# Fourier tower on one core: the next mix's weights in 50 parts by SyncE, VectorE's turn of the pixels one pass later

## The chip, the cores and the metric

One core of a Trainium2 chip runs the whole program in one launch. The metric is the device time in microseconds. Before: 1946.18 us, the median of three runs (1942.17 to 1950.77). One execution was profiled; it took 1942.57 us and its span in the trace is 1940.8 us.

## The reference, cut to what matters

64 images of 64x64 pixels with 3 channels go through a token tower, then attention and a mixture of experts. Only the tower is touched by the change:

```python
x = coords @ fc0_w + fc0_b                       # the lift, 3 -> 32 channels
for sw, cw, cb in (four layers):
    x1 = irfft2(einsum(rfft2(x)[:, :, :20, :20], sw))   # 20x20 modes, 32x32 weights for each
    x2 = einsum('bchw,oc->bohw', x, cw) + cb            # 1x1 convolution
    x = gelu(x1 + x2)
x = gelu(x @ fc1_w + fc1_b) @ fc2_w + fc2_b             # 32 -> 64 -> 1
```

## The kernel before, in words

All of it is float32. Every engine has its own instruction stream; they meet at counting semaphores (`after(eng, s, n)` waits until counter `s` has passed `n`).

**The lift stage.** Images come in 16 quads of 4. For each quad TensorE does `spectrum_h` (L289, transform along the height), VectorE turns the result (L579), TensorE does `spectrum_w` (L296), VectorE keeps it (L587), and TensorE does `lift` (L308), which reads `lift_sb` (97 rows of 640 numbers). ScalarE (L492) and VectorE (L598) then put the spectrum into `spec`. SyncE loads the quads `x_a` into two buffers; it first issues the whole transform table `consts` (696 columns), then quad 0, then `lift_sb`, then quad 1. ScalarE first issues eight loads of constants (L488), and after each of the first ten quads one tenth of `mixw`, the mix weights of layer 0 (L495: 128 rows of 5120 bytes).

**A layer.** `mix` (L338) multiplies 100 groups of modes for all 64 images at once: 3200 matmuls over the four layers. VectorE and ScalarE alternate in copying the result to `mixed`. `mixw` is 128 x 100 x 128 numbers, 6.55 MB, and there is one buffer of it: when the last matmul of `mix` is done, ScalarE issues ten loads of 640 KB for the next layer (L509). The next `mix` waits for them by `ld_mix`. Then comes a loop over the 64 images, written by hand as two peeled passes, a loop with two or four passes a turn, and two peeled passes. Pass `i` on each engine, in its order, with `v` the image's number over all layers:

- TensorE: `inverse_h(v)` (L391), `inverse_w(v+1)` (L354, reads `tt`), `forward_w(v-2)` (L415), `convolve(v+1)` (L369 in layer 0, L380 later, reads `x_in`), `forward_h(v-1)` (L405, reads `x_turned`).
- ScalarE: `gelu(v)` (L514, writes `b_buf`), `keep_spec(v-2)` (L519), and in layers 0 to 2 the store of the image to DRAM (L535, 512 KB).
- VectorE: `turn_y(v-2)` (L634), `turn_u(v+1)` (L617), `turn_x(v)` (L625, turns `b_buf` into `x_turned` for `forward_h(v)` of the next pass).
- SyncE: `load_tt(i+3)` (L210, two DMAs from `mixed` of 60 and 40 KB; their outermost dimension is 2, of 20 runs each, to 40 rows of `tt`), `load_x(i+3)` (L216 64 KB in layer 0; L219 512 KB in layers 1 and 2, the image stored in the layer before).

`tt`, `x_in` and `b_buf` have two buffers each. `load_tt` waits for `inverse_w` two images earlier, `load_x` for `convolve`, `gelu` for the store two images earlier. In layer 3 the pass has `fc1` and `fc2` in place of the forward transforms and no weights are loaded. DMAs of SyncE are in one queue (q1), those of ScalarE in another (q10); both use the same 16 DMA engines. After the tower come attention and experts, where VectorE, TensorE and GpSimd take turns; nothing there is changed.

## Time and profile before

| what | us |
|---|---|
| median of three runs | 1946.18 |
| the profiled execution | 1942.57 |
| its span | 1940.8 |
| lift stage, until the first matmul of mix 0 | 0 to 75.0 |
| mix of layers 0, 1, 2, 3 starts at | 75.0, 443.9, 797.5, 1152.2 |
| attention and experts | from about 1540 |
| PE busy | 1688.2 (87%) |
| DVE, ACT, POOL busy | 1135.2, 698.4, 90.9 |

Busy time of TensorE is modelled from the pipelined matmuls, so a share near one says that it had work, not that it ran at its peak. Idle time of an engine matters only where another engine waits for it. PEclk is the granted clock of TensorE as a share of 2.4 GHz, so 0.50 is 1.2 GHz. The DMA share is the mean over 16 DMA engines: 0.06 is one engine alone, 0.12 two.

### The profile page before, as it was taken

How to read it: one execution, taken by the hardware profiler on the slowest of the kernel's cores; microseconds unless marked ns; L12 is line 12 of the kernel's file. 1: busy time of each engine (PE TensorE's matmuls, PEld its weight loads, DVE VectorE, ACT ScalarE, POOL GpSimd, SP SyncE). 2: the span in 40 equal slices, each digit the busy share in tenths (PEclk: the TensorE clock that was granted, in tenths of full speed). 3: DMA queues.
4: the chain of work that ended last, by engine and by line, in shares of the span. 5: the costliest groups of instructions: out<-in, count | busy, mean ns of one | idle time of the engine just before them, and what ended most of it. 6: DMA issues, size and time to landing. Idle time of an engine off the chain costs nothing. (4 is left out here: it accounts for less than half of the span.)

```text
span 1940.8 us, 99229 instructions
## 1 busy us (share of the span) xinstructions
PE 1688.2 (87%) x44176; PEld 996.7 (51%) x44176; DVE 1135.2 (58%) x1907; ACT 698.4 (36%) x903; POOL 90.9 (5%) x76
## 2 busy tenths in 40 slices
PE   6969999987799999859999988999999468686767
PEld 4846666665455555635555555333334143545343
DVE  4437777772588888438888853333333346464645
ACT  1313333321233333213333324555555334343433
POOL 0000000000000000000000000000000104040404
PEclk9879999997899999879999989999999759595959
DMA  5154444443577777267777732333333200000000
GB/s 175 58 212 140 140 140 140 142 155 138 200 250 253 250 249 256 81 244 248 254 250 254 250 143 98 120 119 120 120 123 123 66 1 5 7 5 5 4 1 5
DMA packets 106293, 269.16 MB, mean 139 GB/s; under 512 B 19198, under 2 KB 50623, under 8 KB 106080
## 3 DMA queue, kind: packets, MB, share of 16 engines
q1 hardware_dynamic: 71712, 140.36, 21.3%
q10 hardware_dynamic: 34496, 127.57, 18.8%
q8 instruction: 66, 1.08, 0.2%
q14 instruction: 19, 0.16, 0.0%
HBM read 138.91 MB, written 102.76 MB: 125 GB/s over the span
## 5 line engine op out<-in xcount | busy, mean ns | idle before, releaser
L617 DVE STREAM_TRANSPOSE u_sb<-ps 128x1024 f32<-128x1024 f32 x256 | 320.1, 1251 | 291.8 <-PE ps L354 291.8
L514 ACT ACTIVATE b_buf<-ps 128x1024 f32<-128x1024 f32 x256 | 261.6, 1022 | 606.2 <-PE ps L391 603.2
L391 PEld LDWEIGHTS ps<-consts,u_sb 64*64 64x64 f32 x16384 | 272.1, 136 | 123.0 <-issue 123.0
L634 DVE STREAM_TRANSPOSE y_sb<-ps 128x512 f32<-128x512 f32 x384 | 252.4, 695 | 101.2 <-PE ps L405 98.6
L391 PE MATMUL ps<-consts,u_sb 64*64 64x64 f32 x16384 | 298.1, 222 | 9.9 <-DVE u_sb L617 6.6
L354 PE MATMUL ps<-tt,consts 64*64 64x256 f32 (+1 forms) x2048 | 222.2, 453 | 50.8 <-DMA tt<-mixed 47.0
L625 DVE STREAM_TRANSPOSE x_turned_g<-b_buf 128x512 f32<-128x512 f32 x384 | 242.6, 670 | 2.5 <-ACT b_buf L514 2.5
L405 PE MATMUL ps<-x_turned_g,consts 32*64 32x256 f32 x6144 | 223.3, 395 | 6.5 <-issue 6.5
L380 PE MATMUL ps<-x_in,conv_sb 64*64 64x512 f32 x1536 | 211.1, 617 | 4.1 <-DVE mixed L606 2.7
L405 PEld LDWEIGHTS ps<-x_turned_g,consts 32*64 32x64 f32 x6144 | 116.6, 134 | 132.7 <-issue 113.9
L415 PEld LDWEIGHTS ps<-consts,y_sb 128*32 128x32 f32 x7680 | 90.7, 113 | 127.1 <-DVE y_sb L634 120.2
L426 PE MATMUL ps<-b_buf,fc_sb 64*64 64x512 f32 x1024 | 139.9, 608 | 2.6 <-issue 2.6
L519 ACT ACTIVATE spec<-ps 128x200 f32 (+1 forms) x192 | 100.6, 524 | 112.9 <-PE ps L415 112.7
L415 PE MATMUL ps<-consts,y_sb 128*32 128x40 f32 x7680 | 114.7, 207 | 15.2 <-DVE y_sb L634 9.8
L641 DVE TENSOR_SCALAR y_sb<-ps,fc2b_sb 128x512 f32<-128x512 f32 x64 | 48.0, 751 | 104.3 <-PE ps L435 104.3
L1012 ACT ACTIVATE relu<-bank,b_sb 128x512 f32<-128x512 f32 x128 | 81.7, 684 | 64.0 <-PE bank L923 63.9
L369 PE MATMUL ps<-x_in,comb 64*64 64x64 f32 x4096 | 91.7, 226 | 14.5 <-PE ps L369 10.8
L338 PE MATMUL ps<-mixw,spec 128*32 128x128 f32 x3200 | 95.4, 285 | 3.1 <-issue 2.3
L338 PEld LDWEIGHTS ps<-mixw,spec 128*32 128x32 f32 x3200 | 94.4, 116 | 3.7 <-issue 3.7
L541 ACT ACTIVATE spec<-ps,fc1b_sb 128x1024 f32<-128x1024 f32 x64 | 71.3, 1113 | 69.6 <-PE ps L426 69.6
L541 ACT ACTIVATE x_turned_g<-ps,fc1b_sb 128x1024 f32<-128x1024 f32 x64 | 71.2, 1113 | 68.2 <-PE ps L426 68.2
L823 POOL TENSOR_TENSOR z_sb<-z_sb,weighed 128x512 f32<-128x512 f32 x64 | 81.7, 1277 | 295.1 <-DVE weighed L1195 294.5
(142 smaller groups left out, 1350.2 us busy)
## 6 DMA issues: line engine op xcount, KB each, us to landing
x_pixels<-b_buf ACTq DMA_DIRECT2D x192, 512.0 KB, 5.8
x_in<-x_pixels SPq DMA_DIRECT2D x192, 512.0 KB
mixw<-in_mix_w ACTq DMA_DIRECT2D x40, 640.0 KB, 9.0
tt<-mixed SPq DMA_DIRECT2D x256, 60.0 KB
tt<-mixed SPq DMA_DIRECT2D x256, 40.0 KB
x_in<-in_x_cols SPq DMA_DIRECT2D x64, 64.0 KB
x_a<-in_x_rows SPq DMA_DIRECT2D x16, 192.0 KB, 3.8
h_tokens<-y_sb SPq DMA_DIRECT2D x128, 8.0 KB
```

The costliest lines, as they stand in the source:

```text
L338: last = mm(ps[j * 32:(j + 1) * 32, bank, n * 128:(n + 1) * 128], spec[:, mode, j // 2, j % 2 * 32:(j % 2 + 1) * 32], mixw[:, mode, :], st ...
L354: last = mm(u_ps[cols, k, 0:n], inv_w[parity][rows, cols], tt[u][rows, 0:n], start=True, stop=True, skip_group_check=True)
L380: last = mm(x_ps[y * 64:(y + 1) * 64, x, :], conv_sb[x * 64:(x + 1) * 64, layer, :], x_in[u][x * 64:(x + 1) * 64, y * 512:(y + 1) * 512], ...
L391: last = mm(x_ps[x * 64:(x + 1) * 64, y, t * 64:(t + 1) * 64], u_sb[y * 64:(y + 1) * 64, t * 128 + x * 64:t * 128 + (x + 1) * 64], inv_h[y ...
L405: last = mm(y_ps[q][y * 64:(y + 1) * 64, :], fwd_h[hh][q * 32:(q + 1) * 32, :], src, start=hh == 0, stop=hh == 1, skip_group_check=True)
L415: last = mm(s_ps[j * 32:(j + 1) * 32, k * 40:(k + 1) * 40], y_sb[:, k * 128 + j * 32:k * 128 + (j + 1) * 32], fwd_w[parity], start=True, s ...
L426: last = mm(g_ps[y * F1F:(y + 1) * F1F, x, :], fc1_sb[x * 64:(x + 1) * 64, k, :], b_buf[u][x * 64:(x + 1) * 64, y * 512:(y + 1) * 512], st ...
L514: act.activation(b_buf[u][:, :], x_f, ACT.Gelu).then_inc(act_b, 1)
L541: act.activation(g_sb[u][:, 2 * k:2 * k + 2, :].rearrange("p a b -> p (a b)"), g_f, ACT.Gelu, bias=fc1b_sb[:, :]).then_inc(act_g, 1)
L617: dve.transpose(u_sb[:, :].rearrange("p (x o b) -> p o x b", o=C, b=2), u_ps.rearrange("p k (n o q) -> p o (k n) q", o=C, q=4)).then_inc(d ...
L625: last = dve.transpose(x_turned[u][:, half].rearrange("p (k c t b) -> p t k c b", k=2, c=16, t=8), b_buf[u][:, half].rearrange("p (t k c b ...
L634: last = dve.transpose(y_sb[:, :].rearrange("p (k c q) -> p c k q", c=C, q=4)[:, n * 16:(n + 1) * 16], ps[:, 2 + 4 * n:4 + 4 * n, 0:256].r ...
```

## The change

Four things are changed.

1. The weights of the next layer's mix are issued by SyncE in 50 parts of 128 KB (128 rows of 1024 bytes), one at the end of SyncE's passes 4 to 53 of layers 0, 1 and 2 (`load_mix`). ScalarE's ten loads at the end of each mix are gone. Layer 0's own weights still come from ScalarE in ten loads in the lift stage.
2. `lift_sb` and its source are 128 rows in place of 97. TensorE still reads 97.
3. The first loads are in another order: quad 0, 168 columns of `consts` that the lift stage needs, quad 1, `lift_sb`. The other 528 columns and ScalarE's eight constants, nine loads in all, are issued by ScalarE after its eleventh quad. The columns of `consts` are reordered for that.
4. VectorE's `turn_x` is one pass later and stands between `turn_y` and `turn_u`: the pass is `turn_y(v-2)`, `turn_x(v-1)`, `turn_u(v+1)`.

```diff
@@ -124,15 +124,15 @@
         fc2b_sb = sb("fc2b_sb", [128, 1])
         first_sb = sb("first_sb", [128, 128])
         fc0_sb = sb("fc0_sb", [128, 4, 128])
-        lift_sb = sb("lift_sb", [97, KHH * 128])
+        lift_sb = sb("lift_sb", [128, KHH * 128])
         x_a = [sb(f"x_a{u}", [128, Q * 96]) for u in range(2)]
         yx_sb = [sb(f"yx_sb{u}", [128, Q * 96]) for u in range(2)]
         sx_sb = [sb(f"sx_sb{u}", [97, Q * 40]) for u in range(2)]
         table = sb("table", [128, 1])
 
-        fwd_pair, fwd_h, inv_h = consts[:, 0:128], [consts[:, 128:192], consts[:, 192:256]], consts[:, 256:320]
-        inv_w = [consts[:, 320:448], consts[:, 448:576]]
-        fwd_plain, fwd_w = consts[:, 576:616], [consts[:, 616:656], consts[:, 656:696]]
+        fwd_pair, fwd_plain = consts[:, 0:128], consts[:, 128:168]
+        fwd_h, inv_h = [consts[:, 168:232], consts[:, 232:296]], consts[:, 296:360]
+        inv_w, fwd_w = [consts[:, 360:488], consts[:, 488:616]], [consts[:, 616:656], consts[:, 656:696]]
 
         ps = ctx.enter_context(nc.psum_tensor("ps", [128, 8, 512], f32))
         x_ps, g_ps, u_ps, t_ps = ps[:, 0:2], ps[:, 2:4], ps[:, 4:6], ps[:, 6:8]
...
@@ -175,7 +175,7 @@
             eng.wait_ge(s, n + 1)
 
         block = ctx.enter_context(nc.Block())
-        NCONST = 8
+        NCONST = 9
         FIRST, LAST = 0, LAYERS - 1
 
         def image_loop(eng, body, unroll):
...
@@ -193,14 +193,14 @@
 
         @block.sync
         def _(sp):
-            sp.dma_start(consts[:, :], dft).then_inc(ld_dft, 16)
             sp.dma_start(x_a[0][:, :], x_rows[0]).then_inc(ld_a[0], 16)
+            sp.dma_start(consts[:, 0:168], dft[:, 0:168]).then_inc(ld_dft, 16)
+            sp.dma_start(x_a[1][:, :], x_rows[1]).then_inc(ld_a[1], 16)
             sp.dma_start(lift_sb[:, :], fc0_spec).then_inc(ld_lift, 16)
             for s in counted:
                 sp.sem_inc(s, 1)
-            for q in range(1, QUADS):
-                if q >= 2:
-                    sp.wait_ge(pe_yx, q - 1)
+            for q in range(2, QUADS):
+                sp.wait_ge(pe_yx, q - 1)
                 sp.dma_start(x_a[q % 2][:, :], x_rows[q]).then_inc(ld_a[q % 2], 16)
             for u in range(2):
                 sp.dma_start(x_in[u][:, 0:128], x_cols[u]).then_inc(ld_x[u], 16)
...
@@ -220,6 +220,11 @@
                     elif layer < LAST:
                         after(sp, st_x[u], (layer * (GI // 2) + 1) * 16)
                         sp.dma_start(x_in[u][:, :], x_dram[u]).then_inc(ld_x[u], 16)
+
+                def load_mix(c):
+                    after(sp, pe_mix, (layer + 1) * (MIXS // 4))
+                    sp.dma_start(mixw[:, 2 * c:2 * c + 2, :].rearrange("p m o -> p (m o)"),
+                                 mix_w[(layer + 1) * (MIXS // WCH) + 2 * c // WCH][:, 2 * c % WCH * 128:(2 * c % WCH + 2) * 128]).then_inc(ld_mix, 16)
 
                 after(sp, dve_mix, layer * 13 + 5)
                 after(sp, act_mix, layer * 12 + 5)
...
@@ -246,6 +251,8 @@
                     if i + 1 < GI:
                         after(sp, pe_c, v + 2)
                         load_x(i + 3)
+                    if layer < LAST and 4 <= i < 4 + MIXS // 2:
+                        load_mix(i - 4)
                     if layer == LAST:
                         if i > 1:
                             store_h(i - 2)
...
@@ -305,7 +312,7 @@
                 else:
                     pe.wait_ge(ld_lift, 16)
                 for k in range(KHH):
-                    last = mm(t_ps[:, k // 3, k % 3 * 160:(k % 3 + 1) * 160], lift_sb[:, k * 128:(k + 1) * 128], sx_sb[q % 2][:, :],
+                    last = mm(t_ps[:, k // 3, k % 3 * 160:(k % 3 + 1) * 160], lift_sb[0:97, k * 128:(k + 1) * 128], sx_sb[q % 2][:, :],
                               start=True, stop=True, skip_group_check=True)
                 last.then_inc(pe_lift, 1)
 
...
@@ -322,7 +329,7 @@
             first_weights()
 
             def mix(layer):
-                pe.wait_ge(ld_mix, (layer + 1) * 16 * (MIXS // WCH))
+                pe.wait_ge(ld_mix, 16 * (MIXS // WCH + layer * (MIXS // 2)))
                 if layer == FIRST:
                     pe.wait_ge(act_comb, 1)
                 else:
...
@@ -482,17 +489,17 @@
 
         @block.scalar
         def _(act):
-            for dst, src in ((conv_sb[:, :, :], conv_w), (convb_raw[:, :], conv_b.to_broadcast([64, LAYERS * 128])), (fc1_sb[:, :, :], fc1_w),
-                             (fc1b_sb[:, :], fc1_b), (fc2_sb[:, :], fc2_w), (fc2b_sb[:, :], fc2_b.to_broadcast([128, 1])),
-                             (first_sb[:, :], first_w), (fc0_sb[:, :, :], fc0_w)):
-                act.dma_start(dst, src).then_inc(ld_const, 16)
-
             for q in range(QUADS):
                 act.wait_ge(pe_lift, q + 1)
                 act.activation(spec[:, 3 * MODES:5 * MODES, :, q * Q:(q + 1) * Q].rearrange("p (a k) r i -> p a i (k r)", a=2),
                                t_ps[:, 1, 0:320].rearrange("p (a i m) -> p a i m", a=2, i=Q), ACT.Copy).then_inc(act_lift, 1)
                 if q < MIXS // WCH:
                     act.dma_start(mixw[:, q * WCH:(q + 1) * WCH, :].rearrange("p m o -> p (m o)"), mix_w[q]).then_inc(ld_mix, 16)
+                if q == MIXS // WCH:
+                    for dst, src in ((consts[:, 168:696], dft[:, 168:696]), (conv_sb[:, :, :], conv_w), (convb_raw[:, :], conv_b.to_broadcast([64, LAYERS * 128])), (fc1_sb[:, :, :], fc1_w),
+                                     (fc1b_sb[:, :], fc1_b), (fc2_sb[:, :], fc2_w), (fc2b_sb[:, :], fc2_b.to_broadcast([128, 1])),
+                                     (first_sb[:, :], first_w), (fc0_sb[:, :, :], fc0_w)):
+                        act.dma_start(dst, src).then_inc(ld_const, 16)
             act.wait_ge(pe_comb, 1)
             act.activation(comb[:, :], t_ps[:, 0, :], ACT.Copy).then_inc(act_comb, 1)
             act.wait_ge(ld_const, 16 * NCONST)
...
@@ -503,11 +510,6 @@
                     after(act, pe_mix, layer * (MIXS // 4) + k + 1)
                     act.activation(mixed_rows(k), ps[:, MIX_BANKS[k % 6], :].rearrange("p (k c) -> p k c", k=4),
                                    ACT.Copy).then_inc(act_mix, 1)
-                if layer < LAST:
-                    after(act, pe_mix, (layer + 1) * (MIXS // 4))
-                    for c in range(MIXS // WCH):
-                        act.dma_start(mixw[:, c * WCH:(c + 1) * WCH, :].rearrange("p m o -> p (m o)"),
-                                      mix_w[(layer + 1) * (MIXS // WCH) + c]).then_inc(ld_mix, 16)
 
             def gelu(v, u):
                 after(act, pe_x, v + 1)
...
@@ -649,9 +651,10 @@
                     v = v0 + i
                     if not at(i, 0, 1):
                         turn_y(v - 2)
+                    if not at(i, 0):
+                        turn_x(v - 1, 1 - u)
                     if not at(i, GI - 1):
                         turn_u(v + 1)
-                    turn_x(v, u)
 
                 def last_pass(i, half, u):
                     v = v0 + i
...
@@ -663,6 +666,7 @@
                 if layer < LAST:
                     image_loop(dve, layer_pass, UNROLL[layer])
                     turn_y(v0 + GI - 2)
+                    turn_x(v0 + GI - 1, 1)
                     turn_y(v0 + GI - 1)
                 else:
                     image_loop(dve, last_pass, UNROLL[layer])
...
@@ -1267,7 +1271,7 @@
                 fc0[m, :, p, t, :, row:row + 3] = a[tok + "fc0_w"].T[:, None]
                 fc0[m, :, p, t, :, 48] = a[tok + "fc0_b"][:, None]
 
-    fc0s = _np.zeros((97, KHH, C, 4), f)
+    fc0s = _np.zeros((128, KHH, C, 4), f)
     for kh in range(MODES):
         fc0s[3 * kh:3 * kh + 3, kh // 4, :, kh % 4] = a[tok + "fc0_w"]
     fc0s[96, 0, :, 0] = a[tok + "fc0_b"]
```

## Rows read from the trace of the kernel before

**Rows 1.** The head of the page.
```profile
span 1940.8 us, 99229 instructions
```

**Rows 2.** Timeline, lift stage: start, length, engine, line, operation, idle before it, releaser.
```profile
4.31 0.51 ACTq L488 DMA_DIRECT2D fc_sb<-in_fc_w  x1
5.73 1.62 PE L289 MATMUL ps<-x_a,consts 128*128 128x384 f32 x2 [5.73 <-DMA x_a<-in_x_rows]
17.55 1.65 PE L289 MATMUL ps<-x_a,consts 128*128 128x384 f32 x2 [10.21 <-DMA x_a<-in_x_rows]
...
22.62 3.04 PE L308 MATMUL ps<-sx_sb,lift_sb 97*128 97x160 f32 x10
...
43.58 0.91 ACT L492 ACTIVATE spec<-ps 128x320 f32<-128x320 f32 x1 [1.99 <-PE ps L308]
```

**Rows 3.** Busy time by window: length, PE, PEld, DVE, ACT, POOL, PEclk, DMA, GB/s.
```profile
12.00:16.00 4.00, 0.00 (x0) 0.00 (x0) 0.00 (x0) 0.00 (x0) 0.00 (x0) 1.00 0.06 25
...
472.00:482.00 10.00, 2.85 (x56) 1.67 (x60) 1.25 (x1) 0.00 (x0) 0.00 (x0) 0.50 1.02 399
...
494.80:497.80 3.00, 3.00 (x24) 1.04 (x27) 1.67 (x2) 0.00 (x0) 0.00 (x0) 0.50 0.16 56
...
537.00:781.00 244.00, 242.13 (x8094) 134.60 (x8089) 199.39 (x267) 82.94 (x107) 0.00 (x0) 1.00 0.73 252
```

**Rows 4.** Timeline, the head of layer 0's image loop.
```profile
99.47 0.69 PE L369 MATMUL ps<-x_in,comb 64*64 64x64 f32 x32 [0.90 <-DVE mixed L606]
...
107.76 1.54 PE L354 MATMUL ps<-tt,consts 64*64 64x384 f32 x8 [6.72 <-DMA tt<-mixed]
...
131.71 1.25 DVE L617 STREAM_TRANSPOSE u_sb<-ps 128x1024 f32<-128x1024 f32 x1 [0.34 <-PE ps L354]
```

**Rows 5.** Timeline, TensorE at the head of layer 3, and VectorE there.
```profile
1177.34 1.09 PE L380 MATMUL ps<-x_in,conv_sb 64*64 64x512 f32 x8 [0.90 <-DVE mixed L606]
...
1181.03 1.25 DVE L617 STREAM_TRANSPOSE u_sb<-ps 128x1024 f32<-128x1024 f32 x1 [3.84 <-PE ps L354]
...
1187.58 1.25 DVE L617 STREAM_TRANSPOSE u_sb<-ps 128x1024 f32<-128x1024 f32 x1 [2.04 <-PE ps L354]
```

**Rows 6.** Timeline, TensorE in the first 46 us of layer 1's images.
```profile
468.27 1.09 PE L380 MATMUL ps<-x_in,conv_sb 64*64 64x512 f32 x8 [0.90 <-DVE mixed L606]
477.69 1.55 PE L354 MATMUL ps<-tt,consts 64*64 64x384 f32 x8 [8.33 <-DMA tt<-mixed]
...
513.27 0.34 PE L391 MATMUL ps<-consts,u_sb 64*64 64x64 f32 x5 [3.22 <-issue]
```

**Rows 7.** VectorE's L617 between 480 and 800 us: durations min/median/max, first to last start.
```profile
L617 DVE STREAM_TRANSPOSE u_sb<-ps x64: 1249/1251/1252, 479.3 to 781.0; 128x1024 f32<-128x1024 f32 x64
```

**Rows 8.** Timeline, TensorE's L354 in three early and two later passes of layer 1.
```profile
528.25 0.82 PE L354 MATMUL ps<-tt,consts 64*64 64x384 f32 x8
...
532.67 0.81 PE L354 MATMUL ps<-tt,consts 64*64 64x384 f32 x8
...
537.43 0.86 PE L354 MATMUL ps<-tt,consts 64*64 64x384 f32 x8 [0.16 <-DMA tt<-mixed]
...
606.09 0.86 PE L354 MATMUL ps<-tt,consts 64*64 64x384 f32 x8
...
610.67 0.86 PE L354 MATMUL ps<-tt,consts 64*64 64x384 f32 x8
```

**Rows 9.** DMA busy tenths in 40 slices: layer 1, 600 to 618.3 us.
```profile
DMA  9998994115999899511599989831169998982115
```

**Rows 10.** The same strip for layer 0, 394 to 412.3 us.
```profile
DMA  9953210013998521100159983210001999622100
```

**Rows 11.** Timeline, VectorE in one pass of layer 1.
```profile
605.07 1.32 DVE L634 STREAM_TRANSPOSE y_sb<-ps 128x512 f32<-128x512 f32 x2 [0.19 <-PE ps L405]
607.02 1.25 DVE L617 STREAM_TRANSPOSE u_sb<-ps 128x1024 f32<-128x1024 f32 x1 [0.63 <-PE ps L354]
608.20 1.26 DVE L625 STREAM_TRANSPOSE x_turned_g<-b_buf 128x512 f32<-128x512 f32 x2
```

More of the change, by code:

```diff
@@ L76, in dft_constants @@
     fwd_plain = fw_of.reshape(2, WL, 2, 2 * MODES).transpose(0, 2, 1, 3).reshape(128, 2 * MODES)
-    parts = [fh_pair.reshape(128, 128), np.concatenate([fh_halves] * 4), np.concatenate([ih] * 2), *inv, fwd_plain, *fwd]
+    parts = [fh_pair.reshape(128, 128), fwd_plain, np.concatenate([fh_halves] * 4), np.concatenate([ih] * 2), *inv, *fwd]
     return (np.concatenate(parts, 1) * 0.125).astype(np.float32)
@@ L1296 @@
         "conv_w": conv.reshape(128, LAYERS, 64), "conv_b": convb.reshape(1, LAYERS * 128), "first_w": first.reshape(128, 128),
-        "fc0_w": fc0.reshape(128, 4, 128), "fc0_spec": fc0s.reshape(97, KHH * 128),
+        "fc0_w": fc0.reshape(128, 4, 128), "fc0_spec": fc0s.reshape(128, KHH * 128),
         "fc1_w": fc1.reshape(128, 2, F1F), "fc1_b": fc1b, "fc2_w": fc2.reshape(128, C),
```

## The prediction, made before the result

> **What bounds the kernel now.** I went by the profiled execution (1942.57 us, span 1940.8 [rows 1], so 1.8 us lie outside the span) and looked first at busy time by window, then at timelines where TensorE stood idle, then at the DMA strips. Three places matter.
>
> In the lift stage TensorE does quad 0 at 5.73 us and then stands until 17.55 us, waiting for the load of quad 1 [rows 2]. From 12 to 16 us the DMA share is 0.06 at 25 GB/s, one of sixteen engines alone [rows 3]. The only large load then in flight is `lift_sb` with 97 rows, issued ahead of quad 1. One engine carries all of it, and quad 1's share on that engine comes behind.
>
> At the head of layer 0 the `convolve` starts at 99.47 us and the first `inverse_w` at 107.76, after 6.72 us of wait for `tt`; the fourth image's `turn_u` starts at 131.71 [rows 4]. Layer 1 shows the same with 8.33 us of wait [rows 6]. In layer 3, where no weights are loaded, the first `turn_u` follows the `convolve` by 1181.03 - 1177.34 = 3.7 us and two more take 1187.58 - 1181.03 = 6.6 us [rows 5]. In between, ScalarE's ten weight loads keep all sixteen DMA engines full: share 1.02 at 399 GB/s, 25 GB/s an engine [rows 3]. So `tt` queues behind 6.55 MB. TensorE's clock was granted at 0.50 there, the 1.2 GHz level [rows 3].
>
> The third place decides the change. In layer 1 the passes first come every 532.67 - 528.25 = 4.42 us, but later every 610.67 - 606.09 = 4.58 us [rows 8]. The PE column is nearly full in both and doesn't tell them apart. At 537.43 the `inverse_w` waited 0.16 us for `tt`, and that is just where 4.42 turns into 4.58 [rows 8]. The DMA strip of four later passes never falls to 0; its lowest digit is 1, that is about two engines of sixteen always busy [rows 9]. In layer 0 the strip does reach 0 between passes [rows 10]. When `tt` loads run alone the share is 0.16 at 56 GB/s, about two engines at 28 [rows 3]. I read this so: `tt` goes through two engines only, and in layers 1 and 2 these two are the bound although the mean share is 0.73 [rows 3]. Their work in a pass, from these rates: the image load and the image store give each engine 64 KB, at 25 GB/s 2.6 us; `tt` is 100 KB over two engines, at 25 to 28 GB/s 2.0 to 1.8 us. Together 4.4 to 4.7, and 4.58 is measured.
>
> **The change part by part.**
>
> *Start.* With 128 rows `lift_sb` should spread over all engines, as the other 128-row loads do (399 GB/s over sixteen, [rows 3]). `spectrum_h` of quad 1 can then follow quad 0's at 5.73 + 1.62 = 7.35 us in place of 17.55: 10.2 us. Quad 0 itself may start sooner, since 84 KB of table must land in place of 348 (264 KB less at 399 GB/s is 0.7 us): 0 to 2. Quad 2 is only asked for when quad 0 is done, which can cost 0 to 1.3. I take 11, with 9 and 12.2 as ends; `lift(0)` would start near 11.6 in place of 22.62 [rows 2].
>
> ScalarE's nine issues after quad 10 cost it 0.51 us each, 4.6 us, where it now waits 1.99 us before its next activation [rows 2]. It comes 2.6 us late once, and TensorE's `lift` of two quads later waits for it. Some 0.6 us of slack may take a part: cost 2, between 1.5 and 2.6. The loads have over 10 us until they are needed. Their absence from the first microseconds is in the 11. Start in all: 9 us gained (6.4 to 10.7).
>
> *Layer 0.* Before, `convolve` to the fourth `turn_u` takes 131.71 - 99.47 = 32.2 us [rows 4]. Without the weights: 3.7 + 6.6 as in layer 3 [rows 5], and one nearly full pass of 4.4. That is 14.7: 17.5 us gained (15 to 19), low clock included, since layer 3's rows are at the high level. The later parts cost nothing here: the two engines have a store (32 KB, 1.3 us), `tt` (2.0), 4 KB of pixels (0.2) and a part (8 KB, 0.3), 3.8 us in passes of some 4.9, and the strip has room [rows 10]. The loads wait for nothing but TensorE's finished mix. On SyncE's queue a part stands behind `load_x` and ahead of the next `load_tt`, which has two passes until it is needed.
>
> *Layers 1 and 2.* Here nothing hides the parts. A part gives each engine 8 KB, at 25 GB/s 0.33 us; 50 parts are 16.4 us on the two bounding engines. The ten old loads were 400 KB an engine, also 16.4 us at the same rate. So the work is only moved, and passes with a part should come every 4.58 + 0.33 = 4.91 us. What can be gained is the time in which the two engines had nothing to do. From the `convolve` at 468.27 [rows 6] to the last `turn_u` at 781.0 [rows 7] are 312.7 us. Their work in it: 64 passes of 4.58, 293.1, less two image loads that landed before, one that isn't needed yet and two stores that come after (5 of 1.3 us), plus 16.4 and some 2 for the first landing and the last step: 305. So 7.7 us were idle. They lie between the stalled head and 537 us, where TensorE was the bound at 4.42 and once stood 3.22 us at 513.27 with nothing to wait for but its own instructions [rows 6]. With parts spread out the two engines are full from about the fourth pass; I leave 1.2 us idle and take 6.5 us a layer, 13 for both. Ends: the price of a part. The lowest is 8 KB at 28 GB/s, 0.29 us (2 us more a layer). The highest is the stage's mean rate, 128 KB at 252 GB/s [rows 3], 0.52 us, which takes 9.5 us a layer and turns it into -3. I take 0.33, as the full-load row is the nearest.
>
> A rule of the Trainium skill speaks against this part. DMA: Bandwidth & Descriptors, section Bandwidth, says to batch DMAs to 1 MiB or more, with a table that has 64 KB in 0.95 us and 1 MB in 6.15; by it a 128 KB part would be about 1.3 us, my estimate from that table, and 50 of them 65 us a layer in place of 16. The rows above have 28 GB/s an engine for the smallest loads of this kernel, so I don't put it in the sum; it is a rival below.
>
> *VectorE's order.* `turn_y`, `turn_x`, `turn_u` take 1.32, 1.26 and 1.25 us [rows 11], 3.8 in a pass of 4.42 or more. `turn_y` starts when `forward_h` of the pass before ends. In the new order `turn_u` would end about 4.1 us into TensorE's pass, and `inverse_h` of the next needs it at 4.42 at the earliest: 0.3 of slack in TensorE-bound passes, 0.5 to 0.8 in the others. `turn_x` ends at 2.9, before `forward_h` at about 3.3. `gelu` needs `b_buf` free one image later and gets it. I cost it at nothing; if a semaphore's delay ate the slack, 0.1 us in 64 passes of layer 0 would be 6 us, and if it frees TensorE somewhere the gain is as small. At a layer's end one more turn stands before the last `turn_y`, in a wait for TensorE.
>
> **Sum.** 9 + 17.5 + 13 = 39.5 us from 1942.57 is 1903.1. The runs' median is 3.6 us above the profiled one, and I allow one of them: 1904.
>
> **The rivals.**
>
> *Free parts.* If the two engines aren't the bound and 4.58 comes from something else, the parts are hidden and each of layers 1 and 2 gains its whole head: 3.7 + 6.6 + 61 x 4.58 + 4.8 for the stall at 513 is 294.5 against 312.7, 18 each. 9 + 17.5 + 36 gives 1880. Against it: the wait at 537.43 and the strip.
>
> *Dear parts.* At 0.52 us the layers lose 3 each: 9 + 17.5 - 6 gives 1922. Short rows and a third stream speak for it.
>
> *Slower.* A part holds each of the two engines for a time that its size doesn't explain, such as a completion that isn't overlapped. The place is the bounding pair in layers 1 and 2, 100 parts. The change turns slower from (39.5 / 100) + 0.33 = 0.73 us a part; at 1.0 us it is 1904 + 67 = 1971. For it: parts this small from DRAM at this load stand nowhere in the trace. Against it: the `tt` loads, smaller still, keep 28 GB/s an engine. The Trainium skill's batching rule above is of this kind; with its 1.3 us the time would be about 2001.
>
> *The clock.* Passes of 4.91 us with 4.42 of TensorE work leave 0.5 us gaps. If the grant fell to 0.50 in them, as it did in the stalled head [rows 3], the gain of layers 1 and 2 would be gone and more. With the grant 1.00 from 537 to 781 us at gaps of 0.16 I give it little, and put it with the slower case.
>
> **How the numbers follow.** Forecast (1890 to 1915) 0.60; free parts 0.12; dear parts 0.17; slower 0.06; the start or the order of VectorE missing by 10 us or more while the rest holds 0.05. The range 1882 to 1924 leaves out most of the free case's lower half and the slower one. A measurement of this kernel can tell about 0.5%, 10 us, from no change. All cases but the slower one end below 1936: faster 0.91, same 0.03, slower 0.06.
>
> **What would show it.** Quad 1's `spectrum_h` near 7 us; a gap of 2 us in the lift stage at quad 11 or 12; the first `tt` wait of layer 0 below 2 us and the clock 1.00 there; passes of layers 1 and 2 near 4.9 us from about the fifth to the 53rd, then 4.58, with TensorE waiting for `tt`, and layer 0 at its old pace. Passes at 4.58 with parts in them would make me wrong on the bound, at 5.1 or more on the price; a `turn_u` as the releaser of `inverse_h` would make me wrong on VectorE's order.

## The result: 0.96% faster, about half of what was forecast

The changed kernel takes 1926.56 us, the median of 8 runs (1917.47 to 1932.36), against 1945.63 us for the kernel before (8 runs, 1939.62 to 1951.39). The ratio is 0.9904, with a 95% interval of 0.9885 to 0.9923: faster by 1.0%. The forecast was 1904 with a range of 1882 to 1924, so the sign is right, the gain of 19 us is a little under half of the 39.5 us of the sum, and the time lies outside the range. The profiled execution took 1920.78 us, its span is 1919.0 us.

The two spans differ by 1940.8 - 1919.0 = 21.8 us. Split at the first `convolve` and the last `turn_u` of each layer, the difference is:

| stretch | before | after | gained | forecast |
|---|---|---|---|---|
| start to the `convolve` of layer 0 | 99.5 | 85.0 | 14.4 | 9 |
| layer 0, `convolve` to the last `turn_u` | 326.4 | 318.1 | 8.3 | 17.5 |
| from there to layer 1's `convolve` | 42.4 | 42.5 | -0.1 | 0 |
| layer 1, the same stretch | 312.8 | 314.3 | -1.5 | 6.5 |
| from there to layer 2's | 41.4 | 40.7 | 0.7 | 0 |
| layer 2, the same stretch | 313.0 | 314.3 | -1.3 | 6.5 |
| the rest | 805.3 | 804.1 | 1.2 | 0 |

The start gave more than forecast, the three loops over the images 5.5 us in all where 30.5 were forecast. First the start. These are rows of the timeline of the changed kernel's lift stage (start, length, engine, line, operation, idle before it and releaser), which answer to [rows 2]:

```profile
3.44 3.16 PE L296 MATMUL ps<-x_a,consts 128*128 128x384 f32 x4 [3.44 <-DMA consts<-in_dft]
...
9.39 1.63 PE L315 MATMUL ps<-sx_sb,lift_sb 97*128 97x160 f32 x10
...
44.50 0.70 ACT L494 ACTIVATE spec<-ps 128x320 f32<-128x320 f32 x1 [3.63 <-issue]
45.35 1.60 PE L315 MATMUL ps<-sx_sb,lift_sb 97*128 97x160 f32 x10 [1.31 <-ACT spec L494]
```

Both quads' `spectrum_h` now stand in one row at 3.44 us (four matmuls), the wait of 10.21 us is gone, and `lift(0)` is at 9.39 in place of 22.62. ScalarE is busy with its issues for 3.63 us once, and TensorE waits 1.31 us for it.

The same view at the heads of layer 0 and of layer 1, TensorE's rows, which answer to [rows 4] and [rows 6]:

```profile
85.04 0.69 PE L376 MATMUL ps<-x_in,comb 64*64 64x64 f32 x32 [0.91 <-DVE mixed L608]
...
87.81 0.86 PE L361 MATMUL ps<-tt,consts 64*64 64x384 f32 x8 [1.21 <-DMA tt<-mixed]
...
102.66 0.38 PE L422 MATMUL ps<-consts,y_sb 128*32 128x40 f32 x18 [0.70 <-issue]
...
109.16 0.98 PE L398 MATMUL ps<-consts,u_sb 64*64 64x64 f32 x51 [3.21 <-issue]
...
113.10 0.34 PE L376 MATMUL ps<-x_in,comb 64*64 64x64 f32 x7 [1.14 <-issue]
...
116.14 1.88 PE L398 MATMUL ps<-consts,u_sb 64*64 64x64 f32 x64
...
445.62 1.09 PE L387 MATMUL ps<-x_in,conv_sb 64*64 64x512 f32 x8 [0.90 <-DVE mixed L608]
...
448.38 1.13 PE L361 MATMUL ps<-tt,consts 64*64 64x384 f32 x8 [1.67 <-DMA tt<-mixed]
...
475.09 0.33 PE L398 MATMUL ps<-consts,u_sb 64*64 64x64 f32 x5 [3.74 <-issue]
```

The waits for `tt` fell from 6.72 and 8.33 us to 1.21 and 1.67. What is new in layer 0 are the rows that wait for "issue", that is, for nothing that the profile shows; such a wait is called a stall below. In the row at 116.14 the 64 matmuls of `inverse_h` take 1.88 us, at the full clock 1.16. Layer 1 had such a stall before [rows 6] and still has it, at the same matmul group (the last five of an `inverse_h`).

The windows of the changed kernel, with the columns of [rows 3], show the clock after the stalls of layer 0, around that of layer 1, and in the long part of layer 1:

```profile
109.00:113.00 4.00, 2.76 (x126) 1.96 (x126) 1.25 (x1) 1.54 (x2) 0.00 (x0) 1.00 0.10 33
113.00:117.00 4.00, 3.73 (x103) 2.57 (x107) 0.63 (x1) 0.00 (x0) 0.00 (x0) 0.67 0.42 149
...
470.00:475.00 5.00, 1.35 (x75) 1.01 (x60) 2.50 (x4) 0.00 (x0) 0.00 (x0) 1.00 0.59 198
475.00:480.00 5.00, 4.91 (x93) 2.05 (x92) 1.25 (x1) 1.54 (x2) 0.00 (x0) 0.66 0.35 129
...
500.00:740.00 240.00, 225.06 (x7448) 124.71 (x7440) 176.98 (x245) 75.44 (x98) 0.00 (x0) 1.00 0.73 259
```

A granted clock of 0.66 in a window is partly the level 1.00 (2.4 GHz) and partly 0.50 (1.2 GHz). These two stalls are thus paid again in slow matmuls right behind them. In the last row TensorE is busy 94% of the time, against 99% before in [rows 3]: it now waits in each pass.

VectorE's `turn_u` in layers 0 and 1 (durations min/median/max, first to last start), of which the second answers to [rows 7]:

```profile
L619 DVE STREAM_TRANSPOSE u_sb<-ps x64: 1206/1208/1252, 88.7 to 403.1; 128x1024 f32<-128x1024 f32 x64
...
L619 DVE STREAM_TRANSPOSE u_sb<-ps x64: 1207/1209/1252, 449.6 to 759.9; 128x1024 f32<-128x1024 f32 x64
```

From the starts of these 64 transposes the pace of the passes can be read. In layer 0 the time from `convolve` to the fourth `turn_u` is 17.5 us in place of 32.2, but the next two take 16.3 in place of 10.6. In layer 1 it is 17.2 in place of 32.6; the next three take 19.9 in place of 19.5; the remaining 57 take 277.2 in place of 260.7. The passes with a part come every 4.92 us, the last five every 4.56, against 4.58 before [rows 8].

### The profile page after: what moved, and what is told of

Read it like the earlier page. It is cut to its first block and busy times, and to the rows that moved or that the text cites. A ratio compares the mean times of both kernels' runs of the same rounds, so it can differ in the third digit from the quotient of the medians.

```text
span 1919.0 us, 99350 instructions
## 1 busy us (share of the span) xinstructions
PE 1686.9 (88%) x44176; PEld 991.9 (52%) x44176; DVE 1113.2 (58%) x1907; ACT 699.2 (36%) x903; POOL 91.1 (5%) x76
## 3 DMA queue, kind: packets, MB, share of 16 engines
q8 instruction: 66, 1.08, 0.2%
## 5 line engine op out<-in xcount | busy, mean ns | idle before, releaser
L619 DVE STREAM_TRANSPOSE u_sb<-ps 128x1024 f32<-128x1024 f32 x256 | 312.7, 1222 | 152.8 <-PE ps L361 152.8
L422 PE MATMUL ps<-consts,y_sb 128*32 128x40 f32 x7680 | 114.9, 207 | 14.8 <-DVE y_sb L636 9.7
```

The source lines that it names most:

```text
L422: last = mm(s_ps[j * 32:(j + 1) * 32, k * 40:(k + 1) * 40], y_sb[:, k * 128 + j * 32:k * 128 + (j + 1) * 32], fwd_w[parity], start=True, s ...
L619: dve.transpose(u_sb[:, :].rearrange("p (x o b) -> p o x b", o=C, b=2), u_ps.rearrange("p k (n o q) -> p o (k n) q", o=C, q=4)).then_inc(d ...
```

## The experiments

The theory after the result had three parts; the recorded expectations below use the letters A and B anew, each for its own run. (A) The head gains were real, but were partly handed on to a stall in which TensorE waits for its own instructions. (B) In layers 1 and 2 two DMA engines are the bound, and a part costs 0.34 us there. (C) `tt` binds because each of its loads goes to two engines only. Rivals were VectorE's new order, a price of a part by its number and not by its bytes, a queue effect of SyncE, and a pace that has nothing to do with the two engines.

### One part of the change at a time

`start_only` is the kernel before with points 2 and 3 of the change, `parts_only` with point 1, `dve_only` with point 4. `after_dveold` is the changed kernel without point 4.

> The kernel before with the new lift stage alone (padded lift_sb, first loads reordered, constants after quad 10). Theory A (each part acts by itself): the 14 us that the changed trace shows at layer 0's first convolve come back whole, about 1931; the heads of the layers stay as before, first turn_u of layer 0 some 10 us after the convolve. Theory B (a shorter lift stage is partly given back at layer 0's head, because TensorE's instructions arrive late): gain of 8 or less, about 1937, with a new stall in layer 0's first passes.

> The kernel before with the weights in 50 parts by SyncE alone. Theory A (the head gains are eaten by TensorE's stalls for instructions and by 4.93 us passes): layer 0 gains 8, layers 1 and 2 lose 1 to 2 each, total about 1940 with the stalls of 3 us in layer 0's fourth pass and 4 us in layer 1's fifth. Theory B (the changed order of VectorE causes the stalls): none of these stalls here and about 1925 or less.

> The kernel before with turn_x one pass later alone. Theory A: no effect, within 2 us of before. Theory B (the order costs TensorE something): slower by 5 us or more, with layer 0's passes longer than 4.89 us or new idle time before inverse_h.

> The changed kernel with VectorE's old order. Theory A: the same time as the changed kernel, 1921 to 1931, and the same stalls. Theory B (the new order did harm): 5 us or more below the changed kernel. A third view (the new order helps at late data, since turn_x doesn't stand behind a late turn_u): 3 us or more above it.

| kernel | median us | runs | ratio to before | 95% interval |
|---|---|---|---|---|
| `start_only` | 1926.74 | 4 | 0.9916 | 0.9884 to 0.9947 |
| `parts_only` | 1936.61 | 10 | 0.9970 | 0.9952 to 0.9989 |
| `dve_only` | 1944.39 | 10 | 1.0012 | 0.9991 to 1.0032 |
| `after_dveold` | 1929.33 | 5 | 0.9905 | 0.9873 to 0.9938 |

The order of VectorE is worth nothing that can be measured, alone or within the change. The start alone gives 16 us, nearly the whole gain. The parts alone give 0.3%, some 6 us. Together that is 1.14% against the 0.96% measured, and the intervals overlap. In the profiled execution of `parts_only` layer 0 gains 9.6 us and layers 1 and 2 lose 7.1 and 0.9 us; 1 to 2 each had been expected, and layer 1's passes of 5.01 us are the reason.

`start_only` keeps the `tt` wait and has no long stall for instructions in layer 0. `parts_only` has the wait removed, and there the stall appears at the very same matmul group (51 of an `inverse_h`), 14 us later in time because its start is the old one. `dve_only`, which still has the wait, has it too. Their rows in the timelines:

```profile
123.35 1.65 PE L398 MATMUL ps<-consts,u_sb 64*64 64x64 f32 x51 [3.21 <-issue]
```

```profile
137.31 0.98 PE L391 MATMUL ps<-consts,u_sb 64*64 64x64 f32 x51 [2.40 <-issue]
```

So in layer 0 the stall is tied to a place in the code, not to anything in the lift stage. Without the old weight loads it is always there: 2.39 to 3.49 us in all 13 traces, each time ahead of the twelfth of the 64 matmuls of the fourth image's `inverse_h`. With them, and so with the wait for `tt`, it is absent in the kernel before, 0.21 us in `start_only` and 0.22 in `before_tt10`, but 2.40 in `dve_only`. That the wait for `tt` gave the instructions time to arrive is therefore likely but not shown. In the kernel before there were two such waits, of 6.72 us [rows 4] and of 5.58:

```profile
124.50 1.54 PE L354 MATMUL ps<-tt,consts 64*64 64x384 f32 x8 [5.58 <-DMA tt<-mixed]
```

No load of instructions starts in the first, and one, at 119.0 us, in the second.

### Is it the instructions? Shorter loops

TensorE's loop holds two passes a turn in layer 0 and four in layers 1 to 3, behind two peeled passes. A pass of layer 1 is 152 matmuls and as many weight loads, 304 instructions, so the first 6 passes run through code for the first time. With two passes a turn in layers 1 and 2 it is the first 4.

```diff
-UNROLL = (2, 4, 4, 4)
+UNROLL = (2, 2, 2, 4)
```

> The changed kernel with two passes a turn in the loops of layers 1 and 2 in place of four, so that only passes 2 and 3 are run for the first time inside the loop. Theory A (the 3.7 us stall in layer 1's fifth pass is TensorE waiting for instructions it hasn't run before): the stall in passes 4 and 5 of layers 1 and 2 goes or moves to pass 3 and shrinks, 3 to 5 us saved in each layer, layer 0 unchanged, about 1918. Theory B (the stall comes from data or the DMA load): it stays where it is, and the time is 1921 to 1931.

Measured: 1916.61 us (4 runs), ratio to before 0.9854 (0.9824 to 0.9884); the changed kernel is at 0.9904. In the timeline of layer 1 the stall of 3.74 us has become

```profile
472.08 0.47 PE L422 MATMUL ps<-consts,y_sb 128*32 128x40 f32 x26 [0.32 <-issue]
```

and the six steps from the first `turn_u` to the seventh take 28.0 and 28.7 us in layers 1 and 2, in place of 33.2 and 33.8, some 5 us less in each. The other traces bear this out. In the five kernels with two passes a turn these six steps take 27.3 to 28.7 us in all ten layers; in the eight with four passes a turn and no old weight loads they take 31.9 to 35.1 us in 15 of 16 layers, and 27.6 in one (layer 1 of `after_20parts`, whose longest stall is 1.64 us). So four passes a turn bring the stall nearly always, not always. From the first to the last `turn_u` less of it is left: 307.5 and 307.9 us in place of 310.3 and 310.4, since the later passes are held by their transfers. The profiled executions thus show 5.3 us in the two layers, and the medians 10; the two intervals just fail to touch (0.9884 and 0.9885), so the direction holds and the size is open.

The instruction loads themselves are in the trace, as a DMA queue of their own. Its row for 88 to 118 us of the changed kernel (packets, MB, share of 16 engines):

```profile
q8 instruction: 6, 0.10, 1.4%
```

Between 125 and 400 us, where the loop of layer 0 only repeats, there is no such row. So 832 instructions, the two passes of layer 0's loop, run again without being loaded again. At the heads a load starts every 3.3 to 7.3 us, and every long stall ends a little over 2 us after one has started: loads at 107.0 and 472.7 us in the changed kernel, stalls that end at 109.16 and 475.09. The traces of all 17 kernels have 61 stalls of 1 us or more in the first 60 us of the image loops of layers 0 to 2, and 59 of them end 2.1 to 3.2 us after a load has started (the other two 1.6 and 3.5), although the loads there are at least 3.3 us apart and 5.4 in the median. So these stalls end with the arrival of instructions. What makes the load itself start late, in some cases only after TensorE has stopped, the traces don't show. The Trainium skill, Runtime: NRT & Kernel Launch, section Instruction fetch mechanics, has instructions come in blocks of 16 KB, 256 of them, fetched ahead and mostly hidden, and advises full unrolling where possible. The size agrees (1.08 MB in 66 loads), but the hiding doesn't hold here: a pass of layer 0 is 416 instructions in 4.9 us, 85 a microsecond, and 256 every 3.3 us are 78. And less unrolling was not slower but faster.

The other direction, for layer 0:

```diff
-UNROLL = (2, 4, 4, 4)
+UNROLL = (4, 4, 4, 4)
```

> The changed kernel with four passes a turn in layer 0 in place of two. Theory A (the stalls are TensorE waiting for instructions it runs for the first time): passes 4 and 5 of layer 0 are first-run code now too and cost some 2 to 4 us more, the seventh image's turn_u comes later against the first than the 35.6 us of the changed kernel, the steady passes stay at 4.89 or a little less; layer 0 3 us longer. Theory B (the stall belongs to the start of the loop, whatever its length): layer 0 within 1 us of 314.4.

One execution: 1923.77 us. Three more instruction loads came, between 116 and 131 us, and layer 0 took 315.6 us from its first to its last `turn_u`, against 314.4. That is 1.2 us of loss. Theory A had expected 3 us and a later seventh `turn_u`; that one comes 35.6 us after the first in both kernels, and the loss lies behind it, where a stall of 0.94 us (at 126.64) is new. The direction is that of theory A, but 1.2 us is no more than such a head differs between executions (below), so for layer 0 the length of the loop decides nothing.

### What a part costs

`after_noparts` loads no weights for layers 1 to 3; their mixes use layer 0's, so what it computes is not the reference's.

```diff
-                    if layer < LAST and 4 <= i < 4 + MIXS // 2:
-                        load_mix(i - 4)
...
-                pe.wait_ge(ld_mix, 16 * (MIXS // WCH + layer * (MIXS // 2)))
+                pe.wait_ge(ld_mix, 16 * (MIXS // WCH))
```

> The changed kernel without any load of the weights of layers 1 to 3, whose mixes use layer 0's weights. Theory A: passes of layers 1 and 2 come at 4.58 all through (0.34 less), 17 us saved in each, while the stalls at the heads of layers 0 to 2 stay, about 1890. Theory B (parts cost little, the stalls come with them): passes hardly change, the head stalls go.

One execution: 1889.12 us. Behind the heads the passes of layers 1 and 2 come every 4.579 us, the old pace. The 64 `turn_u` of layers 1 and 2 span 295.5 and 292.6 us against 310.3 and 310.4 with the parts: 15 and 18 us for 50 parts. A pass with a part takes 4.923, so a part costs 0.34 us. The stalls for instructions stay (4.03 us in layer 1), so the parts don't cause them.

`after_20parts` loads the same bytes in 20 parts of 320 KB, in every third pass from pass 4.

```diff
-                    sp.dma_start(mixw[:, 2 * c:2 * c + 2, :].rearrange("p m o -> p (m o)"),
-                                 mix_w[(layer + 1) * (MIXS // WCH) + 2 * c // WCH][:, 2 * c % WCH * 128:(2 * c % WCH + 2) * 128]).then_inc(ld_mix, 16)
+                    sp.dma_start(mixw[:, 5 * c:5 * c + 5, :].rearrange("p m o -> p (m o)"),
+                                 mix_w[(layer + 1) * (MIXS // WCH) + 5 * c // WCH][:, 5 * c % WCH * 128:(5 * c % WCH + 5) * 128]).then_inc(ld_mix, 16)
...
-                    if layer < LAST and 4 <= i < 4 + MIXS // 2:
-                        load_mix(i - 4)
+                    if layer < LAST and i in range(4, 64, 3) and (i - 4) // 3 < 20:
+                        load_mix((i - 4) // 3)
...
-                pe.wait_ge(ld_mix, 16 * (MIXS // WCH + layer * (MIXS // 2)))
+                pe.wait_ge(ld_mix, 16 * (MIXS // WCH + layer * (MIXS // 5)))
```

> The changed kernel with the next weights in 20 parts of 320 KB (128 rows of 2560 bytes), one in every third pass. Theory A (a part costs by its bytes on the two busy DMA engines): the mean pass stays at 4.92 us, layers 1 and 2 within 2 us of 310.3. Theory B (a part costs by its number, 0.34 us each): 30 parts fewer save 10 us in each layer.

One execution: 1911.37 us. The mean pass is 4.845 us; over the 4.579 of passes without parts that is 0.266 a pass, 3 x 0.266 = 0.80 us for 320 KB. Each engine gets 20 KB of it, 25 GB/s; of the small part it gets 8 KB in 0.34 us, 24 GB/s. The price goes by bytes, within what one execution can tell; by number, at 0.34 us each, the mean pass would have been 4.69. The time is 9.4 us below that of the changed kernel's profiled execution, which is more than the price explains (20 x 0.80 is 16.0, 50 x 0.34 is 17.0 us a layer), and layers 1 and 2, expected within 2 us of 310.3, span 302.9 and 307.6 us. The heads explain most of it. In layer 1 the first six steps take 27.6 us in place of 33.2, because the long stall isn't there; the 57 later ones take 275.2 in place of 277.2. In layer 2 the two are 32.2 for 33.8 and 275.4 for 276.6. Layer 0, where nothing that binds was changed, spans 311.4 us against 314.4, since the step behind the stall took 5.75 us in place of 7.94. Layer 0's head differs by up to 3 us between executions: its first six steps take 32.6 to 35.6 us in seven traces in which nothing of TensorE's loop or of `tt` was changed there.

### Are the two engines the bound?

The loads of `tt` have an outermost dimension of 2, of 20 runs each. `after_tt10` and `before_tt10` cut each of them in two with an outermost dimension of 20; `after_ev10` cuts only the larger, of 60 KB, and leaves the one of 40 KB. The cut is

```diff
-                    sp.dma_start(tt[i % 2][rows:rows + 2 * MODES, 0:n],
-                                 mixed[i:i + GI + 1:GI, :, part, :].rearrange("r k a c -> r k (a c)")).then_inc(ld_tt[i % 2], 16)
+                    for r in range(2):
+                        sp.dma_start(tt[i % 2][rows + r * MODES:rows + (r + 1) * MODES, 0:n],
+                                     mixed[i + r * GI:i + r * GI + 1, :, part, :].rearrange("r k a c -> r k (a c)")).then_inc(ld_tt[i % 2], 16)
...
-                pe.wait_ge(ld_tt[u], loads * 32)
+                pe.wait_ge(ld_tt[u], loads * 64)
```

with `loads * 48` and the old form kept for n == 256 in `after_ev10`.

> The changed kernel with each tt load cut in two, one per row of mixed, so that its outermost dimension is 20 and no longer 2. Theory A (two DMA engines that carry all of tt bound the passes of layers 1 and 2): tt spreads over more engines, the passes with a part fall from 4.92 to 4.42 us, TensorE's own pace, in both layers 1 and 2; 25 us saved in each, about 1880. Theory B (the parts cost by their number or by the mean load): passes stay at 4.9, and SyncE's two more issues a pass may add to it.

> The kernel before with tt cut the same way. Theory A: passes of layers 1 and 2 fall from 4.58 to 4.42, 9 us saved in each layer, about 1925. Theory B: 4.58 stays and the time is that of before.

> The changed kernel with only the 60 KB tt load cut in two, so that SyncE issues three tt loads a pass and not four. Cutting both gave TensorE passes of 4.89 us bound by SyncE, which issued without a pause. Theory A (two DMA engines were the bound, SyncE's issue time was the next one): each of the two engines is left with 2.5 + 0.24 + 0.85 + 0.34 = 3.9 us a pass and SyncE with about 3.3, so passes with a part fall to 4.42 and 25 us are saved in each of layers 1 and 2, about 1880. Theory B (contention on all sixteen engines, or three issues are already too many for SyncE): passes stay above 4.7, less than 10 us saved in each.

| kernel | median us | runs | ratio to before | 95% interval | mean of the last 57 passes of layers 1, 2 |
|---|---|---|---|---|---|
| `after_tt10` | 1928.37 | 6 | 0.9917 | 0.9891 to 0.9944 | 4.78, 4.81 |
| `before_tt10` | 1935.58 | 4 | 0.9942 | 0.9920 to 0.9965 | 4.64, 4.72 |
| `after_ev10` | 1872.23 | 4 | 0.9630 | 0.9596 to 0.9663 | 4.43, 4.43 |

The changed kernel has 4.86 and 4.85 in the last column, the kernel before 4.57 and 4.58. The simple remedy of theory C failed: cutting both loads gains nothing on the changed kernel, where about 1880 us had been expected. On the kernel before it gains 0.6%, and not by the way expected: the passes got longer, and in the profiled execution, the slowest of the four, the `convolve` to the fourth `turn_u` takes 27.3, 22.0 and 24.6 us in place of 32.2, 32.6 and 33.0. The timelines say why the passes gain nothing. In `after_tt10`, rows of SyncE's queue and TensorE:

```profile
599.65 3.35 SPq L211 DMA_DIRECT2D tt<-mixed  x4
...
603.11 0.42 SPq L220 DMA_DIRECT2D x_in<-x_pixels  x1
...
603.57 0.62 SPq L227 DMA_DIRECT2D mixw<-in_mix_w  x1
...
604.23 3.68 SPq L211 DMA_DIRECT2D tt<-mixed  x4
604.90 1.09 PE L388 MATMUL ps<-x_in,conv_sb 64*64 64x512 f32 x8 [1.84 <-DMA x_in<-x_pixels]
```

The four issues take SyncE 3.35 and 3.68 us. With the image and the part it issues for 4.4 to 4.7 us in a pass, and TensorE waits for `x_in`, which stands behind `tt` in the queue. Over 41 passes of layer 1 SyncE issues for 182 of 198 us in `after_tt10`, 79 of 202 in the changed kernel. The median pass of `after_tt10` is 4.51 us; single passes of up to 8.3 lift the mean, and among the issues of 164 `tt` pieces 21 take over 1.2 us. So the two DMA engines no longer hold the pass, and SyncE does, now and then. In the changed kernel an uncut load's issue is 0.51 us (at 599.62). In `after_ev10` SyncE and TensorE show

```profile
599.80 0.82 PE L366 MATMUL ps<-tt,consts 64*64 64x384 f32 x8
...
600.69 1.52 SPq L215 DMA_DIRECT2D tt<-mixed  x2
...
602.26 1.47 SPq L211 DMA_DIRECT2D tt<-mixed  x1
...
604.23 0.81 PE L366 MATMUL ps<-tt,consts 64*64 64x384 f32 x8
```

The two pieces of the cut load are 1.52 us, the uncut one behind them 1.47, so 3.0 in all, and `inverse_w` comes every 4.43 us without a wait: TensorE is the bound again, with a part in the pass. SyncE is close behind, with issues for 163 of 182 us over the same 41 passes. The strips of the DMA share in tenths over 600 to 618.3 us, first the changed kernel's, which answers to [rows 9],

```profile
DMA  1199999994113999989951159989998111799999
```

then that of `after_ev10`:

```profile
DMA  2999999965389999996439998889756899779996
```

Runs of ones, two engines alone, have all but gone, and the passes with a part are shorter by 0.48 us although the bytes are the same. So it is shown that the two engines were the bound: unload them, and the pace falls to TensorE's. The rival that the pace has nothing to do with them is out. The Trainium skill, DMA: Bandwidth & Descriptors, section Why a DMA increments its semaphore by 16 and not by 1, has a DMA use the largest number of engines up to 16 that divides the slowest dimension of both patterns. By it 97 rows go to one engine, the old `tt` loads to two, and the cut ones to ten. The trace agrees for the first two (shares of 0.06 and 0.16, [rows 3]) and the pace of `after_ev10` with the third.

### Put together

`combo` is `after_ev10` with the shorter loops and with ScalarE's nine late loads issued two after each quad from the eleventh on; `spread_unroll2` is the same without the cut of `tt`; `combo_dveold` is `combo` with VectorE's old order. `combo_again` repeats `combo` beside it.

```diff
-                if q == MIXS // WCH:
+                if q >= MIXS // WCH:
...
-                                     (first_sb[:, :], first_w), (fc0_sb[:, :, :], fc0_w)):
+                                     (first_sb[:, :], first_w), (fc0_sb[:, :, :], fc0_w))[2 * (q - 10):2 * (q - 9)]:
```

> The changed kernel with the two smaller mends alone (two passes a turn in layers 1 and 2, constants two to a quad). Theory A: the 1.31 us stall of the lift stage at 45.35 us goes and 1 to 2 us are saved beside the 10 of the shorter loops, about 1915. If the constants' issues weren't on TensorE's path, 1917 as with the loops alone.

> As after_ev10, with two passes a turn in the loops of layers 1 and 2, and ScalarE's nine constant loads two to a quad from the eleventh quad on. Theory A: the three act on different places and add: 8 us below after_ev10 for the loops, 1.3 to 2 for the lift stage, about 1870. Theory B: 1905 to 1915.

> The combination once more, beside the one with VectorE's old order: 1860 to 1872.

> The combination with VectorE's old order. Theory A (no effect where TensorE is the bound): within 3 us of combo_again. Theory B (the new order leaves only 0.3 us of slack ahead of inverse_h and costs something in passes of 4.42 us): this one is 5 us or more faster. Theory C (the new order keeps turn_x from standing behind a turn_u that waits for tt): this one is slower by 5 us or more.

| kernel | median us | runs | ratio to before | 95% interval |
|---|---|---|---|---|
| `spread_unroll2` | 1913.99 | 4 | 0.9864 | 0.9822 to 0.9907 |
| `combo` | 1865.81 | 4 | 0.9601 | 0.9578 to 0.9624 |
| `combo_again` | 1862.11 | 5 | 0.9599 | 0.9575 to 0.9624 |
| `combo_dveold` | 1861.94 | 5 | 0.9590 | 0.9571 to 0.9609 |

The combinations are 4.0 to 4.1% faster than before, four times the gain of the change. Where the later passes aren't held by the two engines, the shorter loops keep their gain: layers 1 and 2 span 281.3 and 280.5 us in `combo`, 286.9 and 284.7 in `after_ev10`. In `spread_unroll2` the row in which TensorE waits for ScalarE's `spec` is gone; next to `after_unroll2` the time can't be told apart. The window of `combo_again` that answers to the long one above:

```profile
500.00:740.00 240.00, 232.27 (x8087) 129.44 (x8080) 194.34 (x269) 82.50 (x107) 0.00 (x0) 0.99 0.82 278
```

In 240 us it runs 8087 matmuls, where the changed kernel ran 7448: 8.6% more.

## Why half of the forecast gain did not come

- **The start (9 forecast, 14.4 measured here): right in its mechanism, its size uncertain.** `lift(0)` came 13.2 us earlier, not 11. Quad 0 gained 2.3 us (0 to 2 were allowed), and the 1.3 us that quad 2 might have cost did not show. ScalarE's issues cost TensorE 1.31 us, not 2. A further 2 us came out of the lift stage, whose first and last `lift` are 45.9 us apart in place of 47.9. The first mix begins 15.4 us earlier, and 1 us of that is given back in it. But 14.4 is one execution. In the nine traces with this very lift stage the `convolve` of layer 0 starts between 82.7 and 91.0 us, so the gain is 8.5 to 16.8. In five of them the ten matmuls of `lift(0)` take 3.04 us in place of 1.63, and `lift(1)` comes 5.1 to 5.2 us after it in place of 2.9.
- **The wait for `tt` at the heads: right.** It fell to 1.21 and 1.67 us, below the 2 that were given.
- **Layer 0's 17.5: this step failed, with 8.3 measured.** It was taken from layer 3's rows [rows 5] for two passes and "one nearly full pass of 4.4", and it ended at the fourth `turn_u`. Up to there 14.8 us were gained: behind the first `turn_u` the steps took 7.9 us for two, in place of 6.6, and 5.9 in place of 4.4, which was short by itself, since a full pass of layer 0 takes 4.89. Of the 14.8 us, 5.7 were given back in the next two passes and 0.7 in the one after, in stalls of 3.21 and 1.14 us for instructions and in the slow matmuls behind them. So 2.7 us of the forecast were never gained, and 6.4 were lost again. `parts_only` shows the same stall with the old start; `start_only`, with the wait for `tt`, has 0.21 us there, but `dve_only`, also with the wait, has 2.40. What was missing is the question of what is late next: here it was TensorE's instructions.
- **Layers 1 and 2, the bound: right.** 4.92 us a pass was 4.91 in the forecast, and `after_ev10` shows that two engines set it. The price of a part is 0.34 us (0.33 forecast). Its upper end of 0.52 and the rival of dear parts are out, and so is the rival of free parts.
- **Layers 1 and 2, the sum: this step failed, 6.5 forecast and -1.5 and -1.3 measured.** The term is "I leave 1.2 us idle". By the prediction's own working the two engines have 305 us of work, so in 314.3 us they stood idle for 9.3, more than the 7.7 of before. Two things were overlooked. First, the ten loads of before filled a time that was otherwise empty, and the parts begin only in pass 4, where the first is issued at 479.2 us. The DMA strips and their totals show it, before from 466 to 476 us (the `convolve` is at 468.27),

```profile
DMA  0002000009939975999999989896999989999999
DMA packets 643, 2.79 MB, mean 279 GB/s; under 512 B 54, under 2 KB 89, under 8 KB 642
```

and after from 445 to 455 us (the `convolve` is at 445.62):

```profile
DMA  0000000111149799986001111111113100000004
DMA packets 323, 0.81 MB, mean 81 GB/s; under 512 B 24, under 2 KB 184, under 8 KB 322
```

A quarter of a microsecond is a slice here; a 0 or a 1 stands in 30 of the 40 slices, and in the 16 with a 0 not even two engines were full. So the head gained 15.3 us up to the fourth `turn_u`, and the parts, now all of them in bound passes, cost the 57 later ones 16.5 us. Second, I had taken the stall at 513.27 [rows 6] as idle time that the parts would fill. It stayed, 3.74 us in place of 3.22. In `after_unroll2` it is 0.32 us, and each layer is 2.8 and 2.5 us shorter. That leaves some 5 us a layer of the missing 8, which I put down to the empty head by these strips; no run moved the parts to the first passes.
- **VectorE's order at nothing: right**, by three pairs of kernels.
- **The slower rival: refuted.** The price is by bytes. The Trainium skill's batching rule (DMA: Bandwidth & Descriptors, section Bandwidth), from which I had estimated 1.3 us for a part, has its table for loads that GpSimd issues. For these parts, which SyncE issues beside other transfers, the estimate was too high: 0.34 us measured, and 320 KB cost 0.80.
- **The clock: small in the passes, real at the stalls.** The grant was 1.00 from 500 to 740 us although TensorE waited in each pass. It was 0.67 and 0.66 in the windows of 4 and 5 us behind the stalls.
- **The range** left out "the head gain is handed on". No case had it, only the dear parts came near (1922), for another reason.

What stays open: why a load of instructions at the heads comes only every 3.3 to 7.3 us, and why layer 1 of `after_20parts` escaped the stall; why the start differs by 8 us between executions; why the passes with parts are 4.92 us in some kernels and layers and 5.01 to 5.02 in others (`parts_only` 5.01 in layer 1 and 4.92 in layer 2, `after_dveold` 5.02 in both).

## What to carry to other kernels

When a wait at the head of a loop is taken away, count how much code the engine then runs for the first time and look in the trace for rows that wait for "issue": the wait may have hidden the arrival of the instructions. A transfer that is spread out of that stretch into passes bound by their transfers is only moved. Read a mean DMA share of 0.73 with the strip beside it: where it never falls to 0 between bursts, a few engines can be the bound, and the remedy is the shape of the loads that use few engines, not their size or order. Cut only as many of them as the issuing engine has time for.

## What the hardware showed that was not expected

- TensorE's straight code ran out of instructions at 69 to 85 a microsecond, with stalls of up to 3.7 us in the changed kernel, while a loop of 832 of them (two passes of layer 0) ran for over 270 us without a single load of instructions. The stalls end 2.1 to 3.2 us after a load has started, in 59 of 61 cases.
- Issuing a DMA costs SyncE by the pattern and by what stands ahead, not by the bytes. In layer 1 of the changed kernel it is 0.33 us for an image of 512 KB and 0.51 for an uncut `tt` load. In `after_ev10` it is 0.71 to 1.01 for each piece of a cut one and 0.56 to 1.93, in the median 1.07, for the uncut 40 KB load behind two such pieces.
- Cutting one 60 KB load in two, the same bytes in one issue more, made the whole kernel 2.8% faster (0.9630 against 0.9904).
